# A second row buffer for batch 14, first expert tiles loaded inside the attention part, and three reorderings

### What is the reference?

```
h = patches(x) @ W + b                       # 16 images, 36 patches of 768 values -> 256
h = concat(cls, h, txt)                      # (16, 165, 256)
h = h + attention(layernorm(h))              # 16 heads of 16, rotary, causal, then W_o
x = layernorm(h)                             # (2640, 256)
logits = x @ router_w                        # 8 experts
gates = softmax(top_k(logits, 2))
# for each token and each of its two experts e:
out_e = layernorm(x + gelu(x @ w1[e] + b1[e]) @ w2[e] + b2[e]) * gamma[e] + beta[e]
return h + sum_e gate_e * out_e
```

### Which lines change?

It does five things. The rows and slot numbers of batch 14 (ASIDE) go into a second buffer, XR2 and slotu2, laid over the query buffer QA, with a semaphore of their own. The expert part's row buffer is allocated outside both parts, so that the attention part can load into it; the key buffer and two small tiles of the attention part lie in it. SyncE loads the first two expert tiles at the end of the attention part. In the iterations b = 17 and b = 18 a few pieces change places. In all iterations TensorE does the output projection of batch b-3 ahead of the ranks of batch b-4.

```diff
+RING = 4
+EARLY_TILES = 2
+def x_buffers(a):
+    return a["rows"][:, :].rearrange("p (c h w) -> p c h w", c=RING, h=2)
+def load_tile(sp, a, table, t, c, nh):
+    row = sp.value_load(table[0:1, bass.ds(t + TILES, 1)], min_val=0, max_val=E * REG)
+    sp.dma_start(x_buffers(a)[:, c, 0:nh], two_halves(a["slots"][bass.ds(row, nh * P), :])).then_inc(a["x_in"][c], 16)
...
-        KA = sb("KA", [P, 3, PAIRS, SR], F16)
+        KA = a["rows"][:, 0:3 * PAIRS * SR // 2].bitcast(F16).rearrange("p (a j t) -> p a j t", a=3, j=PAIRS)
...
+        twin = QA[:, :, :, :].rearrange("p a j t -> p (a j t)").bitcast(F32)
+        XR2 = twin[:, 0:4 * XROW].rearrange("p (a c w) -> p a c w", a=2, c=2)
+        slotu2 = twin[:, 4 * XROW:4 * XROW + 4].bitcast(U32).rearrange("p (a c) -> p a c", a=2)
...
+        ASIDE = NB - 2
+        def buffers_of(b):
+            return (XR2, slotu2) if b == ASIDE else (XR, slotu)
+        def await_scattered(eng, b):
+            if b != ASIDE:
+                await_(eng, "scattered", 64 * min(b, ASIDE))
...
# SyncE, end of the attention part
             sp.wait_ge(s["pads"], 16 * (E + 1))
+            sp.wait_ge(s["tab"], 1)
+            sp.wait_ge(s["st_ps"], 8 * NB)
+            sp.wait_ge(s["scattered"], 64 * (NB - 1))
+            sp.wait_ge(s["scattered2"], 64)
+            for t in range(EARLY_TILES):
+                load_tile(sp, a, table, t, t, 2)
...
# gates, x2_copy, scatter and place: await_scattered and buffers_of(b); for ASIDE also
+                if b == ASIDE:
+                    pool.wait_ge(s["st_ps"], 8 * NB)
...
# GpSimd
+                if b == NB + 1:
+                    select_tail(b - 2)
                 if there(b - 4):
                     gates(b - 4)
-                if there(b - 2):
+                if there(b - 2) and b != NB + 1:
                     select_tail(b - 2)
...
# ScalarE
                     gate_exp(b - 4)
+                    if b == NB + 1:
+                        exps(b - 2, 3)
                     x2_copy(b - 4)
...
# VectorE
+                if b == NB + 2:
+                    residual(b - 3, link3)
                 if there(b - 4):
                     place(b - 4, link)
...
-                if there(b - 3):
+                if there(b - 3) and b != NB + 2:
                     residual(b - 3, link3)
...
# TensorE
             def logits(b):
...
+                await_(pe, "slot_ok", b)
...
+                if b == NB + 1:
+                    scores_turned(b - 2, par, 3)
+                if there(b - 3):
+                    project(b - 3)
                 if there(b - 4):
                     ranks(b - 4)
-                if there(b - 3):
-                    project(b - 3)
...
-                if there(b - 2):
+                if there(b - 2) and b != NB + 1:
                     scores_turned(b - 2, par, 3)
...
# expert part, SyncE
-                if there(t):
+                if there(t) and not (isinstance(t, int) and t < EARLY_TILES):
                     load(t, c)
```

More of the change, by code:

```diff
@@ L194, in stage_attention @@
         e1 = sb("e1", [P, 2, 1], F32)
-        onehot = sb("onehot", [P, 2, 2, E], F32)
+        spare = a["rows"][:, 3 * PAIRS * SR // 2:]
+        onehot, prod = [spare[:, i * 4 * E:(i + 1) * 4 * E].rearrange("p (a c e) -> p a c e", a=2, c=2) for i in range(2)]
         cnt = sb("cnt", [P, 2, E], BF16)
@@ L198, in stage_attention @@
         bases = sb("bases", [P, E], BF16)
-        prod = sb("prod", [P, 2, 2, E], F32)
         slotf = sb("slotf", [P, 2, 2], F32)
         slotu = sb("slotu", [P, 2, 2], U32)
+        twin = QA[:, :, :, :].rearrange("p a j t -> p (a j t)").bitcast(F32)
+        XR2 = twin[:, 0:4 * XROW].rearrange("p (a c w) -> p a c w", a=2, c=2)
+        slotu2 = twin[:, 4 * XROW:4 * XROW + 4].bitcast(U32).rearrange("p (a c) -> p a c", a=2)
         stg = a["stage"][:, :].rearrange("p (a f) -> p a f", a=2)
@@ L237, in stage_attention @@
                  "oh_ok ol_ok pj_ps h2_ok h2_out gate_step ve2_ok rsp2 rs2_ok x2_ok x2b_ok x2t_ps x2t_ok "
-                 "lg_ps df_ok ed_ok cnt_ok rk_ps slot_ok row_ok scattered norm_step route_step place_step norm_step2 c_in cleared_tab setup_step ends_ok tab pads").split()
+                 "lg_ps df_ok ed_ok cnt_ok rk_ps slot_ok row_ok scattered norm_step route_step place_step norm_step2 scattered2 c_in cleared_tab setup_step ends_ok tab pads").split()
         s = {n: sem(n) for n in names}
@@ L439, in gates @@
             def gates(b):
-                gone = 64 * b
-                if not isinstance(b, int):
-                    gone = pool.to_reg(gone)
                 wait_apart(pool, s["ed_ok"], b + 1, s["cleared"])
-                await_(pool, "scattered", gone)
+                await_scattered(pool, b)
+                await_(pool, "row_ok", b)
+                to = buffers_of(b)[0]
+                if b == ASIDE:
+                    pool.wait_ge(s["st_ps"], 8 * NB)
                 pool.wait_ge(s["ready"], 1)
                 nc.gpsimd.tensor_scalar(e1[:, :, :], ed[:, :, :], 1.0, None, ALU.add).then_inc(s["gate_step"], 1)
-                row = XR[:, :, :, D + 1:D + 2].rearrange("p a c o -> p a (c o)")
-                nc.gpsimd.tensor_scalar(row, row, float(S), None, ALU.add)
+                row, next_row = (x[:, :, :, D + 1:D + 2].rearrange("p a c o -> p a (c o)") for x in (XR, to))
+                nc.gpsimd.tensor_scalar(next_row, row, float(2 * S if b == ASIDE + 1 else S), None, ALU.add)
                 pool.wait_ge(s["gate_step"], 2 * b + 1)
-                nc.gpsimd.tensor_tensor(XR[:, :, 0, D:D + 1], e1[:, :, :], minus[:, :, :], ALU.pow).then_inc(s["gate_step"], 1)
+                nc.gpsimd.tensor_tensor(to[:, :, 0, D:D + 1], e1[:, :, :], minus[:, :, :], ALU.pow).then_inc(s["gate_step"], 1)
                 pool.wait_ge(s["gate_step"], 2 * b + 2)
-                nc.gpsimd.tensor_tensor(XR[:, :, 1, D:D + 1], XR[:, :, 0, D:D + 1], ed[:, :, :], ALU.mult).then_inc(s["row_ok"], 1)
+                nc.gpsimd.tensor_tensor(to[:, :, 1, D:D + 1], to[:, :, 0, D:D + 1], ed[:, :, :], ALU.mult).then_inc(s["row_ok"], 1)
             def scatter(b, half):
@@ L460, in scatter @@
                 n = (P, TAIL)[half]
+                rows, slot = buffers_of(b)
+                landed = s["scattered2" if b == ASIDE else "scattered"]
                 for c in range(2):
                     nc.gpsimd.indirect_dma_start(
-                        out=a["slots"], out_offset=bass.IndirectOffsetOnAxis(ap=slotu[0:n, half, c:c + 1], axis=0),
-                        in_=XR[0:n, half, c, :], in_offset=None).then_inc(s["scattered"], 16)
+                        out=a["slots"], out_offset=bass.IndirectOffsetOnAxis(ap=slot[0:n, half, c:c + 1], axis=0),
+                        in_=rows[0:n, half, c, :], in_offset=None).then_inc(landed, 16)
             rsqrt(mv1, rs1, nm1, nb1, "1", 0)
@@ L498, in _ @@
             rounds(pool, one)
-            pool.wait_ge(s["scattered"], 64 * NB)
+            pool.wait_ge(s["scattered"], 64 * (NB - 1))
+            pool.wait_ge(s["scattered2"], 64)
         @block.scalar
@@ L592, in x2_copy @@
                 act.wait_ge(s["x2_ok"], b + 1)
-                await_(act, "scattered", 64 * b)
+                await_scattered(act, b)
+                if b == ASIDE:
+                    act.wait_ge(s["st_ps"], 8 * NB)
                 twice = xn[:, :, :].rearrange("p a (c d) -> p a c d", c=1).to_broadcast([P, 2, 2, D])
-                nc.scalar.activation(XR[:, :, :, 0:D], twice, ACT.Copy).then_inc(s["x2b_ok"], 1)
+                nc.scalar.activation(buffers_of(b)[0][:, :, :, 0:D], twice, ACT.Copy).then_inc(s["x2b_ok"], 1)
             def gate_exp(b):
@@ L775, in place @@
                 link(nc.vector.tensor_tensor(run[:, :], run[:, :], cnt[:, 1, :], ALU.add))
-                await_(dve, "scattered", 64 * b)
-                nc.vector.tensor_copy(slotu[:, :, :], slotf[:, :, :]).then_inc(s["slot_ok"], 1)
+                await_scattered(dve, b)
+                if b == ASIDE:
+                    dve.wait_ge(s["st_ps"], 8 * NB)
+                nc.vector.tensor_copy(buffers_of(b)[1][:, :, :], slotf[:, :, :]).then_inc(s["slot_ok"], 1)
             def clear_setup():
@@ L1126, in _ @@
             rounds(pe, one)
-RING = 4
 FB = 2
@@ L1143, in stage_experts @@
         b2s = sb("b2s", [P, E, D], F32)
-        X = sb("X", [P, RING, 2, XROW], F32)
+        X = x_buffers(a)
         gd = sb("gd", [P, RING, 2, 2], F32)
@@ L1167, in stage_experts @@
         s = {n: sem(n) for n in names}
-        x_in = [sem(f"x_in_{i}") for i in range(RING)]
+        x_in = a["x_in"]
         block = ctx.enter_context(nc.Block())
@@ L1214, in load @@
             def load(t, c):
-                row = sp.value_load(table[0:1, bass.ds(t + TILES, 1)], min_val=0, max_val=E * REG)
                 free = t - (RING - 1)
@@ L1221, in load @@
                 await_(sp, s["xb_ok"], free)
-                nh = halves(t)
```

(6 more changed lines are left out.)

### What did one profiled run look like?

How to read it: one execution, slowest core, us unless ns; L and a number is a source line. 1 busy time by engine, 2 the same in 40 slices (tenths; PEclk the granted TensorE clock), 3 DMA queues, 4 the chain that set the end, 5 groups by cost and what they waited for, 6 DMA issues and landing times. The chain is left out here.

```text
span 711.4 us, 20894 instructions
## 1 busy us (share of the span) xinstructions
PE 582.9 (82%) x7129; PEld 463.3 (65%) x7130; DVE 478.8 (67%) x1254; ACT 360.1 (51%) x750; POOL 427.2 (60%) x512
## 2 busy tenths in 40 slices
PE   4846878888888888977772099999999999999990
PEld 2624556656566665655551079898898898987770
DVE  0436778888888898897753245777667766866751
ACT  1124566656565566664522074564654645645640
POOL 5313447777877778758755212755756657667643
PEclk9887898879778888797865589999999999999995
DMA  7333444434444444443211650423323233233222
GB/s 241 94 107 103 108 114 128 125 88 137 122 122 127 135 129 130 117 115 93 71 51 49 181 206 16 61 47 45 52 38 59 45 44 47 32 42 51 33 24 22
DMA packets 77133, 63.12 MB, mean 89 GB/s; under 512 B 39084, under 2 KB 72152, under 8 KB 76664
## 3 DMA queue, kind: packets, MB, share of 16 engines
q1 hardware_dynamic: 49512, 30.23, 15.7%
q0 software_dynamic: 14224, 11.95, 11.0%
q10 hardware_dynamic: 13312, 19.80, 8.8%
HBM read 36.04 MB, written 17.54 MB: 75 GB/s over the span
## 5 line engine op out<-in xcount | busy, mean ns | idle before, releaser
L1255 PE MATMUL HP<-xh,W1H 128*128 128x256 f16 (+1 forms) x464 | 119.8, 260 | 0.5 <-issue 0.5
L1256 PE MATMUL HP<-xl,W1H 128*128 128x256 f16 (+1 forms) x464 | 118.8, 258 | 0.0
L1257 PE MATMUL HP<-xh,W1L 128*128 128x256 f16 (+1 forms) x464 | 118.7, 257 | 0.0
L1270 PE MATMUL OP<-W2H,hh 128*128 x392 | 106.8, 273 | 0.0
L1272 PE MATMUL OP<-W2H,hl 128*128 x392 | 106.8, 273 | 0.0
L1271 PE MATMUL OP<-W2L,hh 128*128 x392 | 106.8, 273 | 0.0
L1350 DVE TENSOR_TENSOR hl<-hf,hh 128x512 f16<-128x512 f32 (+1 forms) x116 | 82.0, 713 | 28.9 <-ACT hh L1317 28.5
L462 POOL DMA_INDIRECT slots<-XR,slotu x64 | 87.5, 1368 | 22.6 <-issue 19.9
L1307 ACT ACTIVATE hf<-HP,stage 128x256 f32<-128x256 f32 (+1 forms) x232 | 88.4, 432 | 23.8 <-PE HP L1257 23.2
L1429 POOL TENSOR_TENSOR xb<-X,b2s 128x512 f32<-128x512 f32 (+1 forms) x29 | 30.5, 1054 | 104.4 <-DVE stage L1358 88.6
L1441 POOL DMA_INDIRECT out<-y,du x49 | 81.8, 1669 | 13.3 <-issue 11.5
(11 more groups left out here) (197 smaller groups left out, 1518.8 us busy)
## 6 DMA issues: line engine op xcount, KB each, us to landing
stage<-in_w ACTq DMA_DIRECT2D x32, 512.0 KB, 5.9
X<-slots SPq DMA_DIRECT2D x20, 258.0 KB, 2.7
KA<-qkhl SPq DMA_DIRECT2D x96, 41.2 KB
QA<-qkhl SPq DMA_DIRECT2D x96, 41.2 KB
out<-HR SPq DMA_DIRECT2D x15, 128.0 KB
W2L<-in_patch_t SPq DMA_DIRECT2D x6, 288.0 KB, 8.5
H<-in_txt SPq DMA_DIRECT2D x16, 91.0 KB
HR<-in_txt SPq DMA_DIRECT2D x15, 91.0 KB
```

The costliest lines, as they stand in the source:

```text
L1255: mm(out, wh, xh[:, par, k, 0:n], start=(k == 0), stop=False)
L1256: mm(out, wh, xl[:, par, k, 0:n], start=False, stop=False)
L1257: ins = mm(out, wl, xh[:, par, k, 0:n], start=False, stop=(k == KD - 1))
L1270: mm(OP[par][:, half, :], hh[:, par, f, rows], wh, start=(f == 0), stop=False)
```

### How long did it take before?

| what | before |
|---|---|
| median of three runs | 716.87 us |
| profiled execution | 713.12 us, its span 711.4 us |
| PE busy | 582.9 us (82%) |
| VectorE (DVE) busy | 478.8 us (67%) |
| ScalarE (ACT) busy | 360.1 us (51%) |
| GpSimd (POOL) busy | 427.2 us (60%) |
| span 60 to 340 us (attention, steady): PE busy, granted clock | 235.97 us, 0.83 |
| span 340 to 403 us (last batches and the handover) | 28.22 us, 0.65 |
| span 403 to 425 us (first expert tiles) | 15.57 us, 0.76 |
| span 425 to 711 us (experts) | 268.31 us, 0.98 |

### Faster or slower?

The kernel now needs 1.6% less time.

| what | before | after |
|---|---|---|
| median, beside each other | 716.73 us (715.0 to 718.7) | 705.08 us (700.95 to 706.57) |
| ratio | | 0.9838, 95% interval 0.9805 to 0.9872 |
| profiled execution, its span | 713.12, 711.4 us | 705.07, 703.4 us |

The kernel became 11.6 us faster, 1.6%. The two profiled executions differ by 8.0 us: the one of before was faster than the median of its kernel. Executions of before reach from 710.6 to 719.8 us, so one trace of it shows only part of what the medians compare.

What follows compares the result with a forecast made beforehand. The prediction took the handover from attention to expert part to be bound by a chain of small steps, not an engine. A gain of 8 us less 1 us for half clock gave 716.9 - 7 = 709.9 us, range 706 to 714.3.

Steps and rivals of the forecast that it cites:

- the handover: Attention part to expert part: a chain of small steps, shortened by 8 us, less 1 us for half clock.
- The second buffer: Before batch 15's slot cast: batch 14's landing leaves the chain, up to 3.0 us; slots at 382 instead of 387.6.
- The reordered last batches: End of the attention part: with the projection moved ahead, batch 15's residual and logits come about 3 us sooner.
- The start of the expert part and the third tile: At the handover: last landing 6.5 us sooner, expert part's start about 6, third tile, which sets the pace, 8 in all.
- Half clock at the handover: TensorE before the third tile: idles about 3.5 instead of 1.6 us, some next work at half clock; 1 us taken off.
- The steady part: Steady attention iterations: no gain; the counts' wait of 1.22 us goes, but next scores wait for VectorE's maxima anyway.

### Why was the prediction right in direction and wrong in size?

The forecast was 709.9 us with a range from 706 to 714.3; measured were 705.08 us. The direction and most of the handover's mechanism held; the gain was 11.6 us instead of 7. The step that failed put the steady attention part at nothing.

**The main cause.** Two parts of the change make the time, about half each. The first is the handover to the expert part. With the projection put back behind the ranks and all else of the change kept, the kernel takes 710.14 us, which is 6.0 us less than before by the ratio of 0.9916. The second is the projection ahead of the ranks. Taken out of the change it costs the remaining 5.6 us, and alone on the old kernel it brought 717.61 down to 708.8 us. The traces put the two apart: from VectorE's reciprocal for batch 15 (one comes in each iteration, and this is the last) to the end of the kernel it took 346.0 us before, 340.9 after, 341.6 with only the projection put back, and 347.8 with only the projection moved.

**The second buffer: right.** The forecast took up to 3.0 us off the chain for batch 15's slots, which had waited 2.99 us for batch 14's scatters. With the one buffer back the wait returned at 2.95 us and the kernel took 708.91 us, 3.8 us more by medians of four that spread over 8.2 us.

**The reordered last batches: nothing to be seen of them.** The forecast had the residual of batch 15 "about 3 us sooner" by the projection moved ahead and the reorderings. It came 2.3 us sooner (371.93 against 374.22), and counted from batch 15's reciprocal, which itself came 2.9 us sooner in that execution, 0.6 us later. With every reordered piece of iterations 17 and 18 back in its old place the kernel took 704.95 us, as fast as with them. TensorE did these twelve products at half clock, from 369.17 to 371.69, where before it had done the first ones at full clock.

**The start of the expert part and the third tile: right in kind, too large.** The forecast was 6.5 us for the last landing, 6 us for the part's start and 8 us for the third tile. The last scatter was issued 6.3 us sooner, but the last landing, now one of padding rows, came only 4.7 us sooner, at 396.2 us instead of 400.8. SyncE then issued the two early loads and was the last engine out of the attention part at 398.5, so the start came 4.1 us sooner. The third tile was turned 8.0 us sooner, but only 5.1 us of it lie behind batch 15's reciprocal; the rest came from earlier. So the forecast's 8 us matches the trace by luck, and its 7 us for the whole handover compare with 5.1 us in the traces and 6.0 us by the run with the projection put back. With no tile loaded early the kernel took 708.8 us, 3.7 us more.

**Half clock at the handover: held within the allowance.** The forecast took off 1 us because TensorE would wait longer for the third tile, 3.5 us instead of 1.6, and then run at half clock for a while. It waited 1.70 us, since the parameters and the tile landed sooner (9.61 instead of 11.03 us), and it went on at a granted clock of 0.96 in the 22 us that had 0.76 before.

**The steady part: the step that failed.** The forecast said "In the steady part I expect nothing", because TensorE's next scores wait for VectorE's maxima anyway, 0.39 us behind the projection, whether or not the ranks and the projection have waited 1.22 us for VectorE's counts. That reading is right for the iteration it was taken from, and that iteration was not the usual one. Its twelve projection products ran at full clock, 1.2 us from the first start to the last. In nine of the eleven steady iterations after the first they ran at half clock, 2.3 us. In seven of these nine the next scores waited for nothing, and VectorE waited 0.9 to 1.0 us for them instead of 0.48: the projection was on the path. With it ahead of the ranks, TensorE's wait comes behind the projection, eight of the eleven iterations ran it at full clock, and VectorE's wait was 0.48 us each time. Summed over the eleven, VectorE's waits for these scores fell from 8.8 to 5.3 us; they were 5.5 us when only the projection was moved and 9.7 us when only the projection was put back. The twelve iterations lost 3.2 us (236.54 to 233.34 us). With the projection ahead in the steady iterations alone the kernel became faster by 0.35% (interval 0.06% to 0.64%), about 2.5 us. Doing the twelve products once more behind the ranks cost 21.9 us in twelve iterations (737.66 us); doing them once more ahead of the ranks left the time as it was (717.24 against 717.27 us). So the place behind the ranks is dear. That the 3.2 us are these 3.5 us of waits is read from the traces and not shown by a run: waits for input rows changed beside them, in both directions, and no run holds the rest still.

**The clock: not separated from the order.** With the move the time at half clock between 90 and 300 us falls from 71.7 to 52.1 us, and the granted clock rises from 0.83 to 0.88. How much of the move's gain comes from this and how much from the order was not tested apart. The clock alone does not bring time in proportion. Filling the wait for the counts with repeated products raised it to 0.95, with 20.5 us at half clock, and the kernel took 717.24 us, no less than before. The repeated products are about 16 us of work at full clock (twelve times 1.3 us), so this is a net result. The Trainium skill, page "TensorE: Matmul & The Clock Gate", section "HAM oscillation — how this bites in real kernels", prices time at half clock at half of it. By that rule, as an estimate, the 51 us less would be worth 26 us, and 10 us would be left after the added work; measured was a change of -1.1 to +3.0 us. VectorE is as busy as TensorE here (about 180 of 210 us each) and both wait for each other. The measurement decides.

**What stays open.** The move alone was worth 8.5 us (interval 5.4 to 11.5), its steady part 2.5 (0.4 to 4.6), its last three iterations 0.5 (-1.6 to 2.6), and within the change 5.6. These need not add up, since the pieces shift each other, but why the whole is more than its parts was not found. In the same way the second buffer and the early tiles, taken out one at a time, cost 3.8 and 3.7 us where the whole handover is worth 6.0; four executions of each don't settle their shares. The longest of the twelve steady iterations is another open end: 20.9 to 22.7 us with the projection behind the ranks (four traces), at most 20.7 with it ahead (six). In three of the four VectorE stood 1.8 to 2.8 us for the rows of a coming batch, asked for within about a microsecond of two weight loads; whether the projection's place delays those loads was not tested, and one trace with it ahead has such a wait of 1.2 us. No trace shows one of the long executions of before near 719 us. The profiled execution with the filled wait was the fastest of its twelve (711.88 us), with twelve iterations as short as the changed kernel's, and so its trace says little on why the others reach 720.

### What carries over to other kernels?

A wait that is covered in the iteration one looks at is not covered in all. Count in how many iterations it occurs before writing that a stage stays as it is: here the sums of the waits had the counts 12 times and the maxima 7 times, with two pieces in some iterations. Look also at the granted clock of the iteration that is read: at half clock the same twelve products took 2.3 us instead of 1.2, and that is what had to be covered. Work that can stand ahead of a wait instead of behind it can be worth moving even when one iteration shows another wait right behind; price the two places by doing the work twice in each. And where executions of a kernel spread over 9 us, one trace stands for one of them: take the gain from medians, and ask of the trace only where.

### What did the runs show of the hardware?

Twelve 128x256 products took 1.2 us from the first start to the last at full clock and 2.3 us at half. Their cost depended on their place: repeated in the wait for the counts, with the clock rising from 0.83 to 0.95, nothing measurable, and 1.8 us for each repetition behind it, at 0.89. The granted clock is a poor proxy for time where two engines bound the loop: 0.83 and 0.95 went with 717.3 and 717.2 us, the second with the repeated products. And two row loads of 91 and 37 KB, issued within a microsecond of two weight loads of 512 KB, could be used 9.7 us later, while the loads of 258 KB in the expert part took 2.7 us in the median.
